# First chunk of a CIN and MLP tower on eight cores: x read from SBUF, whole slots, earlier remainder, and a remainder matmul on 128 rows

**Trace summary.** How to read it: one execution, slowest core, us unless ns; L and a number is a source line. 1 busy time by engine, 2 the same in 40 slices (tenths; PEclk the granted TensorE clock), 3 DMA queues, 4 the chain that set the end, 5 groups by cost and what they waited for, 6 DMA issues and landing times.

```text
span 322.4 us, 3474 instructions; the slowest of 8 cores (316.3 to 322.4 us)
## 1 busy us (share of the span) xinstructions
PE 303.1 (94%) x1045; PEld 190.4 (59%) x1045; DVE 261.9 (81%) x261; ACT 184.4 (57%) x255; POOL 221.5 (69%) x133
## 2 busy tenths in 40 slices
PE   0596899999999999999999999999998999999997
PEld 0484345556565565655666566556664767666766
DVE  2707697989996999599998996899969996978361
ACT  1303244637675677466675674767737787856532
POOL 2825760797698669777987698489875896962500
PEclk9999699999999999999999999999999999999997
DMA  6286778794798666864968394948582838070000
GB/s 169 79 177 171 199 229 226 222 256 166 143 284 212 257 158 239 181 261 78 355 144 321 66 318 84 328 84 294 119 262 108 245 128 218 5 194 11 2 0 0
DMA packets 25895, 56.36 MB, mean 175 GB/s; under 512 B 5235, under 2 KB 11140, under 8 KB 23700
## 3 DMA queue, kind: packets, MB, share of 16 engines
q1 hardware_dynamic: 23172, 53.35, 54.9%
q0 software_dynamic: 2048, 1.05, 3.8%
q10 hardware_dynamic: 656, 1.74, 1.9%
HBM read 46.16 MB, written 2.10 MB: 150 GB/s over the span
## 4 chain that ended last, share of the span: by engine, by line
PE 81%; issue 7%; DMA 5%; DVE 2%; ACT 2%; SPq 1%; DVEq 0%; ACTq 0%
PE pz L824 36%; PE pz L818 12%; PE pz L834 12%; PE pz L819 11%; DMA XE<-x 3%; DMA XX<-x 2%; PE pz L842 2%; PE pV L867 1%; PE pV L866 1%; DVE pP L515 1%; PE pz L935 1%; PE pz L955 1%; DVE P L500 1%; PE pV L876 1%; ACT Phi L643 1%
## 5 line engine op out<-in xcount | busy, mean ns | idle before, releaser
L453 POOL TENSOR_TENSOR Plo<-P,Phi 128x1024 fp32r<-128x1024 f32 x65 | 156.1, 2410 | 55.0 <-ACT Phi L643 53.5
L824 PE MATMUL pz<-P,W1f 128*128 128x512 f32 x228 | 109.8, 608 | 1.5 <-issue 1.3
L643 ACT CAST Phi<-P 128x1024 fp32r<-128x1024 f32 x70 | 73.1, 1048 | 38.1 <-DVE P L500 34.8
L446 POOL DMA_INDIRECT XG<-in_table,ids_t x64 | 65.2, 1019 | 26.2 <-issue 10.0
L500 DVE TENSOR_TENSOR P<-XE,hrep 128x1024 f32<-128x1024 f32 x61 | 71.6, 1212 | 2.9 <-issue 2.8
L818 PE MATMUL pz<-Phi,W1lo 128*128 128x512 f32 x142 | 71.3, 502 | 0.7 <-ACT Phi L643 0.7
L824 PEld LDWEIGHTS pz<-P,W1f 128*128 128x128 f32 x228 | 43.3, 193 | 39.6 <-issue 35.3
L500 DVE TENSOR_TENSOR P<-XL,hrep 128x1024 f32<-128x1024 f32 x49 | 58.3, 1212 | 0.0
L819 PE MATMUL pz<-Phi,W1hi 128*128 128x512 f32 x142 | 56.1, 395 | 0.0
L500 DVE TENSOR_TENSOR P<-XE,pz 128x1024 f32<-128x1024 f32 x31 | 36.6, 1218 | 12.7 <-PE pz L834 7.9
L834 PE MATMUL pz<-Plo,W1hi 128*128 128x512 f32 x142 | 45.6, 420 | 0.0
(11 more groups left out here) (102 smaller groups left out, 293.6 us busy)
## 6 DMA issues: line engine op xcount, KB each, us to landing
XE<-x SPq DMA_DIRECT2D x32, 512.0 KB, 8.5
XL<-x SPq DMA_DIRECT2D x16, 1024.0 KB
hrepS<-hT_rows SPq DMA_DIRECT2D x30, 256.0 KB
xrepS<-x SPq DMA_DIRECT2D x16, 256.0 KB
XX<-x SPq DMA_DIRECT2D x16, 192.0 KB
x<-XG SPq DMA_DIRECT2D x32, 64.0 KB
W1f<-in_w ACTq DMA_DIRECT2D x1, 1024.0 KB, 7.8
XG<-in_table,ids_t POOLq DMA_INDIRECT x64
```

What stands on the lines that cost most here:

```text
L446: nc.gpsimd.indirect_dma_start(XG[:, c, D * b:D * b + D], None, table, bass.IndirectOffsetOnAxis(ap=idx[:, n:n + 1], axis=0)).then_inc(xg_ ...
L453: nc.gpsimd.tensor_tensor(Plo[:, r, :, :], products_at(x), Phi[:, r, :, :].bitcast(F32), ALU.subtract).then_inc(low_g, 1)
L643: nc.scalar.copy(Phi[:, (x.part - 1) % PART_RING, :, :], products_at(x)).then_inc(hi_ready, 1)
L824: last = nc.tensor.matmul(acc, whole_w[:, first + t, :], whole[:, t, :], start=begins and t == 0, stop=t == 1 and x.kind == "L1" and x is ...
```

**Starting point.**

- time, median of 3 runs: 325.93 us (323.6 to 327.74)
- time of the profiled execution: 324.23 us
- its span on the slowest core: 322.4 us
- spans of the 8 cores: 316.3 to 322.4 us
- mean granted TensorE clock of the cores: 0.976 to 0.994
- busy on the slowest core: PE, DVE, ACT, POOL: 94%, 81%, 57%, 69%
- chain that ended last, share of PE: 81%

**Reference program.**

```python
def _cin(x, Ws, bs):                      # x: (B, 32, 32), gathered from 32 tables
    h = x
    for i, (W, b) in enumerate(zip(Ws, bs)):
        O, H = W.shape[0], h.shape[1]
        z = jnp.einsum('bhd,bmd,ohm->bod', h, x, W.reshape(O, H, F))
        z = jax.nn.relu(z + b[None, :, None])
        if i < n_layers - 1:
            h, direct = z[:, :O // 2, :], z[:, O // 2:, :]
        else:
            direct = z
        directs.append(direct)
    return jnp.sum(jnp.concatenate(directs, axis=1), axis=-1)

e = jnp.stack([tbl_0[ids[:, 0]], ..., tbl_31[ids[:, 31]]], axis=1)
z = _cin(e, (W0, W1, W2), (b0, b1, b2))   # W0, W1: 128 outputs; W2: 1 output
h = jnp.concatenate([z, dense_ctx], axis=1)
h = jnp.maximum(h @ W_top1 + b_top1, 0.0)
h = jnp.maximum(h @ W_top2 + b_top2, 0.0)
y = h @ W_top3
```

**Change tried.** Chunk 0's L0 products read x straight from its loaded tile in SBUF instead of a PSUM copy made by ScalarE. Its two slots are whole (fp32) instead of split. Chunk 0's remainder is loaded between the two loads of rotated copies, and its product is made between the two slot products. The remainder product of step 0 (chunk 1) is also one slot earlier. The warm-up has 40 matmuls instead of 50. The remainder matmul of every chunk takes all 128 rows of PXc, with weights that are zero in the other chunk's 64 rows; W0x and PXc are cleared once for that.

```diff
@@ -37,7 +37,7 @@
 
 
 HOW = dict(zip(range(-1, NQ), [
-    "pv", "wwwwgwpwvw", "wwgwgwwwgw", "gwgwgwpwgw", "gwgpgwwpgw",
+    "ww", "wwwwgwpwvw", "wwgwgwwwgw", "gwgwgwpwgw", "gwgpgwwpgw",
     "gwgwgwpwgw", "gwgwgwpwgw", "gwgwgwpwgw", "gwgpgwwpgw", "gwgwgwpwgw",
     "gwgwgwpwgw", "gwgwgwpwgw", "gwgpgwwpgw", "ggwggwpggw", "ggwggwpggw",
     "ggwggwpggw", "--vgggwpvv",
@@ -66,7 +66,7 @@
 PX_TURN = {q: n for n, step in enumerate(PX_ORDER) for q in PX_STEPS[step]}
 PX_ROWS, PX_LOADED = 2 * F, F + F // 2
 
-WARM_UP, WARM_UP_AGAIN = 50, 3
+WARM_UP, WARM_UP_AGAIN = 40, 3
 TOP_LOAD_STEP = 2
 
 TO_HID1, TO_HID2, TO_Y = [(14, 6), (14, 7), (15, 2), (15, 3)], (15, 6), (15, 8)
@@ -94,7 +94,7 @@
 
 
 def at_px(step):
-    return 1 if step == -1 else AT_PX
+    return 0 if step < 1 else AT_PX
 
 
 def at_px_low(step):
@@ -238,7 +238,7 @@
         feat = sb("feat", [128, B])
 
         W0hi, W0lo = sb("W0hi", [128, W0_TILES, 128], F32R), sb("W0lo", [128, W0_TILES, 128], F32R)
-        W0x = sb("W0x", [128, 128], F32R)
+        W0x = sb("W0x", [128, 2, 128], F32R)
         W1f = sb("W1f", [128, W1_TILES, 128])
         W1hi, W1lo = sb("W1hi", [128, W1_TILES, 128], F32R), sb("W1lo", [128, W1_TILES, 128], F32R)
         W2hi, W2lo = sb("W2hi", [128, W2_TILES, 128], F32R), sb("W2lo", [128, W2_TILES, 128], F32R)
@@ -283,7 +283,7 @@
         h_loaded = [sem(f"h_loaded{half}") for half in range(2)]
         made, hi_ready, low_v, low_g, main_done = (sem("made"), sem("hi_ready"), sem("low_v"), sem("low_g"),
                                                    sem("main_done"))
-        px_made, pxhi_ready = sem("px_made"), sem("pxhi_ready")
+        px_made, pxhi_ready, px_cleared = sem("px_made"), sem("pxhi_ready"), sem("px_cleared")
         z0_done, z0_read, z1_read = sem("z0_done"), sem("z0_read"), sem("z1_read")
         h1_ready, h1lo_ready, direct_used = sem("h1_ready"), sem("h1lo_ready"), sem("direct_used")
         v_done, q_done, z2_sum, z2_ready = sem("v_done"), sem("q_done"), sem("z2_sum"), sem("z2_ready")
@@ -331,11 +331,11 @@
             def written(q):
                 sp.wait_ge(x2_head[q % QUAD], 32 * (q // QUAD + 1))
 
-            def load_early(q):
+            def load_early(q, parts=(0, 1)):
                 written(q)
                 if q >= EARLY_RING:
                     sp.wait_ge(made, slot_of(q - EARLY_RING, "L1", 5).made)
-                for u in range(2):
+                for u in parts:
                     of = bass.AP(tensor=x2.tensor, offset=(2 * q * F + 2 * u) * T,
                                  ap=[[T, F], [SHIFT_S * T, REP], [1, 2 * T]])
                     sp.dma_start(XE[:, q % EARLY_RING, 2 * u:2 * u + 2, :], of).then_inc(
@@ -351,8 +351,10 @@
 
             def load_xrep(q):
                 written(q)
-                if q >= 1:
-                    sp.wait_ge(xrep_ready, q)
+                if q == 1:
+                    sp.wait_ge(made, slot_of(0, "L0", 1).made)
+                elif q >= 2:
+                    sp.wait_ge(xrep_ready, q - 1)
                 of = bass.AP(tensor=x2.tensor, offset=2 * q * F * T, ap=[[T, F], [0, REP], [1, T]])
                 sp.dma_start(xrepS[:, :], of).then_inc(xrep_loaded, 16)
 
@@ -394,8 +396,9 @@
             sp.dma_start(ids_t[:, :], ids).then_inc(idx_loaded, 16)
             write_rows(0)
             load_xrep(0)
-            load_early(0)
+            load_early(0, (0,))
             load_px(0)
+            load_early(0, (1,))
             load_late(0)
             write_rows(1)
             load_xrep(1)
@@ -486,8 +489,11 @@
                     dve.wait_ge(hrep_ready, 2 * x.q + x.half + 1)
                     other = hrep[:, x.half, :]
                 else:
-                    dve.wait_ge(xrep_ready, x.q + 1)
-                    other = pz0[:, :]
+                    if x.q == 0:
+                        dve.wait_ge(xrep_loaded, 16)
+                    else:
+                        dve.wait_ge(xrep_ready, x.q)
+                    other = pz0[:, :] if x.q else xrepS[:, :]
                 rotated, loaded, value = rotations_of(x)
                 dve.wait_ge(loaded, value)
                 return rotated, other
@@ -519,6 +525,8 @@
                 rows, r = px_place(step)
                 n = PX_ORDER.index(step)
                 dve.wait_ge(pxhi_ready, n + 1)
+                if n < 2:
+                    dve.wait_ge(px_cleared, 1)
                 if n >= 2:
                     dve.wait_ge(z0_done, PX_STEPS[PX_ORDER[n - 2]][-1] + 1)
                 nc.vector.scalar_tensor_tensor(PXc[rows, r, :], pP[rows, 0, :], low_t[rows, :],
@@ -557,6 +565,7 @@
             nc.vector.memset(hT_rows[H:128, :], 0.0)
             nc.vector.memset(h1f_rows[H:128, :], 0.0)
             nc.vector.memset(W2f[H:128, :], 0.0)
+            nc.vector.memset(W0x[:, :, :].bitcast(F32), 0.0)
             nc.vector.memset(z2m[:, :, :, :, :], 0.0).then_inc(zeroed, 1)
 
 
@@ -570,8 +579,12 @@
             dve.wait_ge(w_hi, 2)
             nc.vector.tensor_tensor(W0lo[:, :, :], w0a, W0hi[:, :, :].bitcast(F32), ALU.subtract).then_inc(w_lo, 1)
             dve.wait_ge(w0_sum, 4)
-            nc.vector.scalar_tensor_tensor(W0x[:, :], W0xhi[:, :].bitcast(F32), keep_t, w0x[:, 3, :],
-                                           ALU.mult, ALU.add).then_inc(w_lo, 1)
+            dve.wait_ge(zeroed, 2)
+            for half in range(2):
+                rows = slice(64 * half, 64 * half + 64)
+                last = nc.vector.scalar_tensor_tensor(W0x[rows, half, :], W0xhi[rows, :].bitcast(F32), keep_t[rows, :],
+                                                      w0x[rows, 3, :], ALU.mult, ALU.add)
+            last.then_inc(w_lo, 1)
 
             def w1_low():
                 dve.wait_ge(w_hi, 3)
@@ -585,6 +598,7 @@
                 nc.vector.tensor_tensor(W2lo[:, :, :], w2, W2hi[:, :, :].bitcast(F32), ALU.subtract).then_inc(w_lo, 1)
 
             w1_low()
+            nc.vector.memset(PXc[:, :, :].bitcast(F32), 0.0).then_inc(px_cleared, 1)
             for n, x in enumerate(SLOTS):
                 q = x.step
                 product(x)
@@ -652,8 +666,7 @@
 
             def spread_x(q):
 
-                if q >= 1:
-                    act.wait_ge(z0_read, q)
+                act.wait_ge(z0_read, q)
                 act.wait_ge(xrep_loaded, 16 * (q + 1))
                 nc.scalar.copy(pz0[:, :], xrepS[:, :]).then_inc(xrep_ready, 1)
 
@@ -741,7 +754,6 @@
             nc.scalar.copy(W0xhi[:, :], w0x[:, 2, :]).then_inc(w_hi, 1)
             act.wait_ge(w1_loaded, 16)
             nc.scalar.copy(W1hi[:, :, :], W1f[:, :, :]).then_inc(w_hi, 1)
-            spread_x(0)
 
             for q in range(-1, NQ):
                 for x in STEPS[q]:
@@ -805,7 +817,7 @@
                 if begins and x.kind == "L0":
                     if x.q >= 1:
                         pe.wait_ge(z0_read, x.q)
-                    pe.wait_ge(made, slot_of(x.q, "L0", 1).made)
+                        pe.wait_ge(made, slot_of(x.q, "L0", 1).made)
                 if begins and x.kind == "L1" and x.q == 0:
                     pe.wait_ge(w_lo, 3)
                 if begins and x.kind == "L1" and x.q >= 2:
@@ -839,7 +851,7 @@
 
                 n = PX_TURN[q]
                 pe.wait_ge(low_v, PX_LOW[PX_ORDER[n]][1])
-                nc.tensor.matmul(pz0[:, :], W0x[px_rows(q), :], PXc[px_rows(q), n % 2, :], start=False,
+                nc.tensor.matmul(pz0[:, :], W0x[:, (q + 1) % 2, :], PXc[:, n % 2, :], start=False,
                                  stop=True).then_inc(z0_done, 1)
 
             def spread_first_h():
```

**Forecast.** The prediction took TensorE to bound the kernel over most of the span. It summed 325.93 - 4.5 (remainder matmuls) - 2 (head) = 319.4 us, 8 times in 10 between 315.8 and 323.6 us.

**Outcome.** Run time went down by 1.3%.

The changed kernel takes 320.86 us (median of 4 runs; 324.76 us before, in 4 runs). The ratio is 0.9868 with a 95% interval of 0.9822 to 0.9914: faster by 1.3%, 4.3 us. The profiled execution took 319.59 us, and its slowest core spans 317.8 us. In some executions (one of the four after, at 340.17 us, and the profiled ones of two experiments) cores of a die ran at a lower clock throughout; the ratios leave such executions out, and of the two profiles the text names the cores that it reads.

What follows compares the result with a forecast made beforehand.

Steps and rivals of the forecast that it cites:

- TensorE bounds the kernel behind the head: Over most of the span TensorE is the limit: from 60 to 300 us busy 239.19 of 240.00 us, VectorE 215.35 us.
- 0.3 us a chunk, 4.5 us in all: Remainder matmul, once per chunk: 0.09 us lost ahead and 0.20 us behind come back, 15 times on TensorE, about 4.5 us.
- An ordinary matmul with 128 rows: Remainder matmul: with 128 rows instead of 64 it would keep the usual 0.23 us cadence, returning 0.3 us a chunk.
- Chunk 0's remainder matmul 3.0 us earlier: Head: without low parts, remainder product between the loads, matmul at about 29.4 instead of 32.40 us; 0.7 us load delay included.
- 2 of these 3 us survive: Head: of the 3.0 us gained at chunk 0, 2 us count, since chunk 1's loads keep DMA busy until about 37 us.
- The low clock moves rather than appears: Head: fewer warm-up matmuls lengthen TensorE's pause, but it already runs at clock 0.50 there, so the low stretch only shifts.
- The strongest way to the other side: Clock stays low longer from chunk 0, steady gain becomes waits for VectorE's products: head loses 3 us, 1 us gained behind, 328 us.

**Why the sum was right in the steady part and wrong in the head.**

The main cause of the 1.3% is the remainder matmul on 128 rows. Put into the old kernel alone it gives a ratio of 0.9877 (0.9834 to 0.992), the same within the intervals as the whole change (0.9868, 0.9822 to 0.9914); everything else of the change without it gives 1.0036 (1.0007 to 1.0066). The time forecast was 319.4 us and the measured one is 320.86 us. That they are 1.5 us apart is in part luck: the forecast gain was 6.5 us and the measured one is 4.3 us, but the kernel before took 324.76 us this time, 1.2 us less than the 325.93 us that the forecast started from. A gain of over 2%, which was given 0.49, did not come.

**TensorE bounds the kernel behind the head: right.** Behind the first chunks the remainder matmuls follow each other every 16.24 us instead of 16.63 us where nothing disturbs them, while VectorE's work from 60 to 300 us is about the same (216.46 us busy instead of 215.35 us).

**0.3 us a chunk, 4.5 us in all: right in the sum, by two errors that cancel.** A chunk gives 0.36 us (mean from chunk 3 to chunk 15) to 0.39 us (undisturbed), more than the 0.3 us. The forecast counted the 0.09 us ahead of the 64-row matmul and the 0.20 us behind it. A third piece follows later, 0.11 us over the four fp32 matmuls behind it: from the pair ahead of the remainder matmul to the second fp32r matmul behind it there were 3.04 us (76.64 to 79.68 us) and there are 2.64 us (74.88 to 77.52 us), 0.40 us less. On the other hand not 15 spacings but only the 12 from chunk 3 to chunk 15 return it, 4.30 us together. From chunk 1 to chunk 3 it took 31.93 us instead of 31.54 us, with TensorE idle for 0.6 us of it instead of 0.1 us.

**An ordinary matmul with 128 rows: right, and the trace shows where the difference lies.** The 64-row weight load started together with its own matmul, 0.36 us after the previous load had ended, while a 128-row load starts 0.22 us before its matmul, during the one ahead. So the matmul with half the rows cost more than a full one, on both sides of it. The Trainium skill says on the page "TensorEngine Tiling (Array Packing)", section Key Properties: "Changing tiling mode (not just tile) drains the TensorE". The trace is in line with that: a 64-row matmul between 128-row ones cost 0.40 us more than a 128-row one in its place. Whether what is lost is a drain or only the missed overlap of the weight load was not separated.

**Chunk 0's remainder matmul 3.0 us earlier: nearly right.** It starts at 27.12 us instead of 29.42 us in the mean of the cores, 2.3 us earlier. The 0.7 us by which the remainder's load was to push the second load back measured 0.75 us. Too short was the last piece: the matmul was put 0.9 us behind the start of the remainder's low part and starts 1.44 us behind it (26.57 to 28.01 us on the slowest core), since the four fp32 matmuls of the second whole slot stand ahead of it, from 26.59 us on.

**2 of these 3 us survive: wrong, and this is the step that failed.** None survives: chunk 1's remainder matmul starts at 42.86 us instead of 42.71, chunk 3's at 74.80 instead of 74.26. The forecast saw that chunk 1's loads keep the DMA engines busy and took off 1 us for it; it should have taken off everything. From chunk 0's remainder matmul to chunk 1's it takes 15.75 us instead of 13.29 us, with TensorE idle for 4.69 us of it instead of 1.58 us. In that stretch VectorE waits for chunk 1's loads for 2.93 us in the mean of the cores, where it waited for 0.54 us before: 2.4 us more, as much as the head had gained. With the 128 rows alone it waits for 0.19 us, and with everything but the 128 rows for 2.40 us, so the wait comes with the change of the head. The first of these loads is issued at 27.27 us instead of 27.77 us, only 0.5 us earlier. So chunk 1's data did not move with chunk 0's work.

- The order of VectorE's work is not the cause of the whole wait. Chunk 1's remainder product was moved ahead of chunk 1's second product. Its load comes last of chunk 1's, so VectorE waits for it (1.6 us in the mean of the cores, up to 2.35 us; for chunk 1 no core did before) while TensorE waits for the second product. With this product put back behind the second one, that wait is gone, but the waits for the rotated copies grow and 2.74 us remain in all. Chunk 1's remainder matmul starts at 41.48 us, 1.4 us earlier, by as much as two executions with the same head differ (1.6 us); chunk 3's starts at 74.78 us instead of 74.80 us, and the ratio stays at 0.9879.
- The loads bound the head in more than one place. With chunk 0's last 1024 KB load moved behind chunk 1's loads as well, chunk 1's first load is issued at 25.29 us and its remainder matmul starts at 40.05 us, 2.8 us ahead of the changed kernel; chunk 3's starts at 75.27 us. What was gained is waited for at chunk 2: there ScalarE waits on every core (2.5 us in the mean) for the load of the third layer's weights, and its copy of chunk 2's x stands behind them, with the DMA engines fully busy there (277 to 311 GB/s on core 4). That no order of the loads would keep the gain is not shown; only these two were tried, and none that moves the weights.

**The low clock moves rather than appears: right, and it is not where the head's gain went.** TensorE spent 5.1 us of the head at half clock (1.2 of 2.4 GHz) before and 3.4 us after. Seven cores of eight had some of it both times. There is less of it, yet chunk 1 is no earlier, since TensorE was waiting for products. With 50 warm-up matmuls instead of 40, the four cores that could be read reached chunk 1's remainder matmul 0.6 us earlier than the changed kernel's eight cores in the mean, and 1.7 us earlier than its same four. Two executions with the same head differ by 1.6 us there, so what the ten matmuls are worth stays open.

**The strongest way to the other side**, a head that loses 3 us, is in its direction what happened (the head lost 0.54 us up to chunk 3, and without the 128 rows the kernel is 0.4% slower), but with a fifth to two fifths of its size, and through waits for loads more than through the clock. The steady gain did not turn into waits for VectorE's products.

**What to carry to other kernels.**

Price a matmul by what it does to its neighbours: look at the spacing from the matmul ahead of it to the second one behind it, and at where its weight load starts. Zero rows that make it the same shape as the rest can be cheaper than a smaller matmul.

Before you shorten a dependent chain at the start, ask what supplies the next stage. If its data arrive on a timetable of their own, a gain is only real where the stages behind it start earlier too; compare start times at two or three later marks, not at the place of the change. Here the issue of the next chunk's first load would have told it: 0.5 us earlier, not 2.3 us.

When work is moved forward on an in-order engine, look up the landing of its input. A short product that waits for the last of three loads holds up everything behind it. So does a cast of weights that are needed only later: look at which load ended the wait, and not only at the instruction that was waited for.

**What the runs showed that was not expected.**

A 64-row fp32r matmul between 128-row ones cost 0.40 us more than a 128-row one, though it spanned only 0.10 us more in the profile (0.50 against 0.40 us): three quarters of its cost can be seen only in when it and the matmuls behind it start.

The start of this kernel differs between cores and executions by more than the change is worth there: chunk 1's remainder matmul started between 39.42 and 45.93 us on the eight cores before and between 39.12 and 44.86 us after. By chunk 3 the spread has shrunk to 5.4 us before (71.80 to 77.20 us) and 3.9 us after (72.22 to 76.11 us), in part because the cores that are ahead wait longer: in the changed kernel core 3, the first one, took 33.10 us from chunk 1 to chunk 3, with TensorE idle for 1.3 us, and core 6, the last one, 30.90 us without idle time.
